# Rotary partners by DMA, natural order of the head dimensions, high parts on ScalarE, and the next pair's maxima one step later

## The chip, the cores and the metric

The kernel runs on 1 core of a Trainium2 chip. Its time is the device time of one execution in microseconds (us). The kernel before took 1520.99 us, the median of 3 runs (1518.43 to 1524.29).

The engines are TensorE (PE; PEld is its weight loads), VectorE (DVE), ScalarE (ACT), GpSimd (POOL) and SyncE (SP), which here only issues DMAs. Each runs its own list of instructions in order and waits on semaphores.

## The reference, cut to what matters

Input x is 2 x 1024 tokens of 256 x 4 values. The program is a token mixer (a causal convolution), a rotary softmax attention with 16 heads of 64 dimensions, a layer of 8 experts, a linear attention and a gated feed-forward part. The change lies in the first attention only:

```
q = jnp.einsum('bsd,hdk->bshk', x, W_Q) + b_Q        # k the same
x_flip = jnp.concatenate([-x[..., n:], x[..., :n]], axis=-1)     # n = 32
return x * cos[None, :, None, :] + x_flip * sin[None, :, None, :]
```

So each of a head's 64 dimensions is turned together with its partner 32 places away. Then come the causal softmax of q k / 8, the product with V and the output projection.

## The kernel before, in words

Heads are worked in 8 pairs: two heads of 64 dimensions fill the 128 partitions. For a pair, PE projects Q and K of all 2048 tokens in 8 units `qk` m = 0 to 7 of 512 tokens (Q and K in turn, line 1617). The rotation of a unit is a chain over four engines, with two buffers for each tile (m % 2):

- ACT adds the bias and puts the unit into `qf` (`evac_qk`, L893).
- DVE swaps the partners into `q_swap` by a stream shuffle within 32 partitions (`swap`, L1173). For that the dimensions stand in another order: partners are 16 partitions apart.
- POOL multiplies `qf` by the cosines into `q_cos` (L713) and `q_swap` by the signed sines (L716); in pair 0 DVE does the latter (L1191).
- DVE adds the two into `q_rot` (`rotated`, L1179).
- POOL rounds `q_rot` to 16 bits into `hi` (L724) and takes the rest into `lo_q` or `lo_k` (L728). In pair 0 DVE takes the rest (L1198).

POOL also sorts the projection weights into that order, scales them and splits them into 16-bit parts (`permute`, L691 to L697).

SP then copies `hi` and `lo` into the operands of the score products by 12 DMAs for each batch of 1024 tokens (`spread`, L560 to L565). The spread of batch b needs the low parts of the units up to m = 4b + 3.

All of this is done for the next pair while the present one is in its softmax, which goes in NS = 24 steps s. Step s: PE makes the scores of step s + 2 and multiplies the probabilities of step s - 2 with V (L1693); ACT takes the exponentials of step s + 1 (L906) and rounds those of step s to 16 bits (L914); DVE takes the low part of step s - 1 (L1220). Beside this, a table written by hand, `BESIDE`, gives each step its units of other work; all engines follow it in the same order:

```
[("shift", 0, 1), ("qk", 1, 4), ("zt", 0, 0)],
```

is step 7: kind, pair (0 the present, 1 the next) and number. `qk` and `v` are projections of the next pair, `max` the score tiles (PE L1652) whose row maxima DVE takes (L1206), `shift` the turning of the finished maxima (DVE L1214, PE L1661, ACT L931, SP L573), `zt` and `out` the transposes (PE L1701, ACT L936) and the output projection (PE L1709, DVE L1230) of the normalised result; DVE inverts the sums (`invert`, L1225) and ACT divides (L924). On each engine the first two units of a step stand ahead of its softmax work, and the others behind.

On DVE, `swap(m)` stands at the end of the step that has qk m, and `rotated(m)` at the end of the second step after. SP's list within a pair is: the loads of the next weights, `place_shift`, w_o, `spread` of batch 0, `spread` of batch 1, `place_shift`. `max` 0 of the next pair (step 11) is the first that needs its spread of batch 0.

Ahead of pair 0 there is a prologue in which nothing else is in flight: the 8 units are projected and rotated one after the other, spread, and 18 score tiles give the first maxima.

## Time and profile before

| | |
|---|---|
| median of the runs | 1520.99 us |
| the profiled execution's own time | 1520.82 us |
| its span on the core | 1518.7 us |
| PE, DVE, ACT, POOL busy over the span | 76%, 68%, 45%, 35% |
| projection and rotation ahead of pair 0 | about 84 to 120 us |
| softmax steps of the 8 pairs | about 144 to 830 us, some 88 us for a pair |
| experts, linear attention, gated part | behind that, untouched by the change |

Times stand in microseconds from the span's start. A row of the timeline gives start, duration, engine and line, what is written from what, and in brackets the idle time of the engine ahead of it with what ended it. Because a pair lasts about 88 us and all pairs alike, one pair (the steps between 425 and 525 us) stands for seven.

### The profile page before, as it was taken

The numbers are of one execution on the slowest core, as the hardware profiler recorded it, in microseconds if no ns is written. First come the engines' busy times: TensorE is split into PE (matmuls) and PEld (weight loads), VectorE is DVE, ScalarE is ACT, GpSimd is POOL, SyncE is SP. The second block draws the span as 40 slices with busy tenths as digits, with TensorE's granted clock in tenths as the row PEclk, the third lists the DMA queues.
The fourth block names the chain that finished last, engine by engine and source line by source line (L and its number), as shares of the span: only waits on it lengthen the run. The fifth ranks groups of instructions, "written<-read, shape, count | busy, mean of one in ns | idle before, by whom it ended". The sixth has DMA issues, their size and how long they took to land.

```text
span 1518.7 us, 34028 instructions
## 1 busy us (share of the span) xinstructions
PE 1159.5 (76%) x11394; PEld 813.9 (54%) x11395; DVE 1032.2 (68%) x2228; ACT 678.5 (45%) x1366; POOL 535.5 (35%) x565
## 2 busy tenths in 40 slices
PE   5866788887788888889787508999918999876675
PEld 5732555565555555555565506777715666533333
DVE  7788878787687876778775641111137888859887
ACT  2331556665565655666667412332314333342222
POOL 7242826548273653827400260000042332201111
PEclk9876999999999999999998558999969999966655
DMA  4523120301212030121200861111030000000000
GB/s 159 172 60 70 46 53 5 85 12 47 55 44 56 5 84 14 47 53 31 58 2 2 279 213 38 33 35 34 22 107 1 0 0 0 1 1 11 14 14 17
DMA packets 72416, 75.26 MB, mean 50 GB/s; under 512 B 35074, under 2 KB 53891, under 8 KB 72163
## 3 DMA queue, kind: packets, MB, share of 16 engines
q1 hardware_dynamic: 69652, 66.42, 16.0%
q0 software_dynamic: 2640, 7.21, 1.4%
q8 instruction: 74, 1.21, 0.4%
q14 instruction: 50, 0.41, 0.1%
HBM read 38.15 MB, written 10.22 MB: 32 GB/s over the span
## 4 chain that ended last, share of the span: by engine, by line
issue 28%; PE 27%; DVE 23%; POOL 7%; DVEq 5%; SPq 4%; ACT 3%; DMA 3%; POOLq 0%; ACTq 0%
DVE row_max L1206 5%; DVE PT_lo L1220 4%; PE banks L1693 3%; PE banks L1652 3%; PE banks L1709 2%; PE banks L1887 2%; PE banks L1675 2%; PE banks L1676 2%; PE banks L1617 2%; DVE AT_lo L1427 1%; POOL hi L724 1%; PE banks L1626 1%; ACT AT_hi L1033 1%; POOL sorted_x L751 1%; DVE Lr L1520 1%
## 5 line engine op out<-in xcount | busy, mean ns | idle before, releaser
L1206 DVE TENSOR_REDUCE row_max<-banks 128x4 f32<-128x512 f32 x288 | 190.8, 683 | 83.7 <-PE banks L1652 61.2
L1220 DVE TENSOR_TENSOR PT_lo<-P,PT_hi 128x1024 f16<-128x1024 f32 (+1 forms) x192 | 217.7, 1137 | 3.4 <-ACT PT_hi L914 3.2
L906 ACT ACTIVATE P<-banks 128x1024 f32<-128x1024 f32 (+1 forms) x192 | 155.9, 812 | 135.5 <-DVE PT_lo L1220 113.7
L1652 PE MATMUL banks<-K,Q 128*128 128x256 f16 (+3 forms) x480 | 126.3, 313 | 86.1 <-DMA XN<-lo_k 39.3
L914 ACT ACTIVATE PT_hi<-P 128x1024 f16<-128x1024 f32 (+1 forms) x192 | 161.1, 839 | 0.3 <-PE banks L1693 0.3
L1675 PE MATMUL banks<-Q,K 128*128 128x512 f16 (+3 forms) x384 | 131.8, 343 | 4.4 <-DMA Qz<-shift 3.2
L1693 PE MATMUL banks<-V_hi,PT_hi 128*128 128x65 f16 x1152 | 131.4, 199 | 3.9 <-DVE PT_lo L1220 3.9
L1693 PE MATMUL banks<-V_lo,PT_hi 128*128 128x64 f16 x1152 | 131.4, 197 | 0.0
L1693 PE MATMUL banks<-V_hi,PT_lo 128*128 128x65 f16 x1152 | 131.1, 198 | 0.0
L1676 PE MATMUL banks<-Qz,XN 128*128 128x512 f16 (+3 forms) x384 | 128.7, 343 | 0.0
L1652 PEld LDWEIGHTS banks<-K,Q 128*128 128x128 f16 x480 | 47.3, 101 | 134.0 <-DVE row_max L1206 63.4
L1693 PEld LDWEIGHTS banks<-V_hi,PT_hi 128*128 128x128 f16 x1152 | 111.2, 101 | 14.2 <-DVE PT_lo L1220 5.4
L1617 PE MATMUL banks<-xnT,w_qk 128*128 128x512 f16 x384 | 105.3, 418 | 17.5 <-issue 8.4
L1693 PEld LDWEIGHTS banks<-V_lo,PT_hi 128*128 128x128 f16 x1152 | 110.2, 102 | 6.2 <-issue 1.7
L713 POOL TENSOR_TENSOR q_cos<-qf,rope 128x512 f32<-128x512 f32 x64 | 89.3, 1395 | 64.8 <-ACT qf L893 64.7
L1693 PEld LDWEIGHTS banks<-V_hi,PT_lo 128*128 128x128 f16 x1152 | 110.3, 100 | 0.0
L782 POOL TENSOR_SCALAR qz<-qkT,cst 128x256 f32<-128x256 f32 x128 | 59.0, 481 | 127.7 <-DVE qkT L1411 127.7
L1815 PE MATMUL banks<-W,xnT 128*128 x368 | 85.5, 385 | 12.4 <-issue 12.4
L716 POOL TENSOR_TENSOR q_swap<-q_swap,rope 128x512 f32<-128x512 f32 x56 | 82.0, 1464 | 28.6 <-DVE q_swap L1173 28.6
L724 POOL TENSOR_SCALAR hi<-q_rot 128x512 f16<-128x512 f32 x64 | 67.6, 1056 | 48.4 <-DVE q_rot L1179 48.4
L1815 PEld LDWEIGHTS banks<-W,xnT 128*128 128x128 f32 x368 | 68.0, 190 | 26.1 <-issue 17.8
L893 ACT ACTIVATE qf<-banks,b_in 128x512 f32<-128x512 f32 x64 | 43.7, 685 | 78.2 <-PE banks L1617 52.3
(259 smaller groups left out, 3040.7 us busy)
## 6 DMA issues: line engine op xcount, KB each, us to landing
W<-in_L_ffn_W SPq DMA_DIRECT2D x16, 1024.0 KB, 10.4
x_in<-in_x SPq DMA_DIRECT2D x16, 512.0 KB, 3.9
K<-hi SPq DMA_DIRECT2D x64, 128.0 KB, 2.3
Q<-hi SPq DMA_DIRECT2D x32, 128.0 KB, 2.3
Q<-lo_q SPq DMA_DIRECT2D x32, 128.0 KB, 2.3
Qz<-hi SPq DMA_DIRECT2D x32, 128.0 KB, 2.3
XN<-lo_k SPq DMA_DIRECT2D x32, 128.0 KB, 2.3
sorted_x<-zeros POOLq DMA_DIRECT2D x23, 128.0 KB, 4.7
```

What stands on the lines that cost most here:

```text
L713: last = nc.gpsimd.tensor_tensor(q_cos[:, m % 2, :], qf[:, m % 2, :], rope[:, 0, t0:t0 + 512], ALU.mult)
L724: nc.gpsimd.tensor_scalar(part, q_rot[:, k % 2, :], 1.0, 0.0, ALU.mult, ALU.add).then_inc(qk_hi_ready, 1)
L906: nc.scalar.activation(P[:, s % 3, 0:w], bank(2 * (s % 2), 2)[:, 0:w], ACT.Exp).then_inc(probs_ready, 1)
L914: nc.scalar.activation(PT_hi[:, s % 3, 0:w], P[:, s % 3, 0:w], ACT.Copy).then_inc(PT_hi_ready, 1)
L1206: nc.vector.tensor_reduce(row_max[:, h, 4 * u:4 * u + 4], bank(at).rearrange("p (c t) -> p c t", c=4), AX.X, ALU.max).then_inc(row_max_rea ...
L1220: nc.vector.tensor_tensor(PT_lo[:, s % 3, 0:w], P[:, s % 3, 0:w], PT_hi[:, s % 3, 0:w], ALU.subtract).then_inc(PT_lo_ready, 1)
L1617: last = nc.tensor.matmul(bank(b), w_qk16[:, k, m % 2, c, :], x[:, c, m // 2 * 512:m // 2 * 512 + 512], start=(c == 0 and k == 0 and x is ...
L1652: last = nc.tensor.matmul(dst, Q2[:, par, h, b * T + q * 128:b * T + (q + 1) * 128], K2[:, par, h, b * T + ks[0] * 128:b * T + (ks[-1] + 1 ...
L1675: nc.tensor.matmul(dst, K2[:, par, h, keys], Q2[:, par, h, queries], start=True, stop=False)
L1676: last = nc.tensor.matmul(dst, Kz[:, par, h, keys], Qz[:, par, h, queries], start=False, stop=True)
L1693: last = nc.tensor.matmul(bank(4 + n % 2)[:, c:c + wide], X[:, s % 3, cols], V[:, par, 8 * b + k, h, 0:wide], start=first, stop=True, skip ...
L1815: nc.tensor.matmul(bank(6 + u)[:, 0:256], gelT[:, u, f, :], W2[:, bass.ds(e, 1), f, :].rearrange("p a f -> p (a f)"), start=(f == 0), stop ...
```

## The change

- The dimensions stay in natural order, so partners are 32 partitions apart. The bias vectors then load by 2 DMAs instead of 16, and POOL no longer sorts weights: it scales Q's in place (one instruction instead of four).
- `swap` moves from DVE to SP: four DMAs of 32 partitions x 512 columns for a unit.
- `hi` moves from POOL to ACT (`rotated_high`), at the end of the third step after the unit's projection; in pair 0 one unit after `rotated`.
- In `BESIDE`, qk 7 goes from step 12 to step 11, and the first maxima of the next pair from step 11 to step 12, three to a step there; in steps 7 and 19 `zt` stands ahead of `shift`.
- ACT's next `evac_qk` into the same buffer waits for the partner's landing where it waited for the rotation.

```
-            [("shift", 0, 1), ("qk", 1, 4), ("zt", 0, 0)],
+            [("zt", 0, 0), ("qk", 1, 4), ("shift", 0, 1)],
...
-            [("max", 1, 0), ("max", 1, 1)],
-            [("qk", 1, 7), ("max", 1, 2), ("max", 1, 3)],
+            [("qk", 1, 7)],
+            [("max", 1, 0), ("max", 1, 1), ("max", 1, 2)],
...
+            def swap(hp, m):
+                sp.wait_ge(qk_biased, NQK * hp + m + 1)
+                if not isinstance(hp, int) or NQK * hp + m > 0:
+                    sp.wait_ge(qk_rotated, NQK * hp + m)
+                alone(sp)
+                for a in (0, 32, 64, 96):
+                    sp.dma_start(q_swap[a ^ 32:(a ^ 32) + 32, m % 2, :], qf[a:a + 32, m % 2, :]).then_inc(partners_swapped[m % 2], 16)
...
+            for m in range(6):
+                swap(0, m)
             spread(0, 0, 0)
+            swap(0, 6)
+            swap(0, 7)
             spread(0, 0, 1)
...
+                    for m in range(5):
+                        swap(hp + 1, m)
                 place_shift(hp, par, 1)
...
+                    swap(hp + 1, 5)
                     spread(hp + 1, 1 - par, 0)
+                    swap(hp + 1, 6)
+                    swap(hp + 1, 7)
                     spread(hp + 1, 1 - par, 1)
...
-                        nc.gpsimd.tensor_scalar(part, q_rot[:, k % 2, :], 1.0, 0.0, ALU.mult, ALU.add).then_inc(qk_hi_ready, 1)
...
+            def rotated_high(hp, m):
+                act.wait_ge(qk_rotated, NQK * hp + m + 2)
...
+                nc.scalar.activation(hi[:, m % 2, m // 2 * 512:m // 2 * 512 + 512], q_rot[:, m % 2, :], ACT.Copy).then_inc(qk_hi_ready, 1)
...
                     evac_beside(hp, par, units[s][2:])
+                    if not last and s - 3 in QK_AT:
+                        rotated_high(hp + 1, QK_AT.index(s - 3))
...
-                nc.vector.stream_shuffle(q_swap[:, m % 2, :], qf[:, m % 2, :], [(r + 16) % 32 for r in range(32)]).then_inc(partners_swapped, 1)
```

PE in step 7 of pair 0, before. L1661 turns the maxima (`shift`), L1617 is qk 4, L1675 and L1676 are scores, L1701 is `zt`:

```order
L1661 MATMUL banks<-cst,top_score 16x128
L1617 MATMUL banks<-xnT,w_qk 128x512 x6
L1675 MATMUL banks<-Q,K 128x512
L1676 MATMUL banks<-Qz,XN 128x512
...
L1701 MATMUL banks<-cst,z 128x128 x4
```

And in the changed kernel, whose line numbers on PE are higher by 9 (L1710 is `zt`, L1626 qk 4, L1670 the maxima):

```order
L1710 MATMUL banks<-cst,z 128x128 x4
L1626 MATMUL banks<-xnT,w_qk 128x512 x6
L1684 MATMUL banks<-Q,K 128x512
L1685 MATMUL banks<-Qz,XN 128x512
...
L1670 MATMUL banks<-cst,top_score 16x128
```

The transposes of z moved ahead of qk 4, and the maxima behind the scores.

ACT in steps 7 and 8 of pair 0, before (P is the exponential, PT_hi its 16-bit part, qf the biased unit, V_hi the evacuated V):

```order
L906 ACTIVATE P<-banks 128x1024
L931 ACTIVATE shift<-banks 16x128
L893 ACTIVATE qf<-banks,b_in 128x512
L914 ACTIVATE PT_hi<-P 128x384
L936 ACTIVATE zT<-banks,b_v 128x512
...
L893 ACTIVATE qf<-banks,b_in 128x512
L914 ACTIVATE PT_hi<-P 128x1024
L898 ACTIVATE V_hi<-banks 128x8x64
```

The same in the changed kernel, where L907 is `rotated_high`, here of unit 3:

```order
L919 ACTIVATE P<-banks 128x1024
L949 ACTIVATE zT<-banks,b_v 128x512
L898 ACTIVATE qf<-banks,b_in 128x512
L927 ACTIVATE PT_hi<-P 128x384
L944 ACTIVATE shift<-banks 16x128
...
L898 ACTIVATE qf<-banks,b_in 128x512
L927 ACTIVATE PT_hi<-P 128x1024
L911 ACTIVATE V_hi<-banks 128x8x64
L907 ACTIVATE hi<-q_rot 128x512
```

Besides the exchange of `shift` and `zt`, the high part of unit 3 now stands behind the evacuation of the first V unit.

SP in pair 0, before, from the placing of the last maxima to the end of the first spread:

```order
L573 DMA Qz<-shift 1x8x128 x2
L590 DMA w_o<-in_L_attn_W_O 128x256
L560 DMA Q<-hi 64x1024
L561 DMA Q<-lo_q 64x1024
L562 DMA K<-hi 64x1024
L563 DMA K<-hi 64x1024
L564 DMA Qz<-hi 64x1024
L565 DMA XN<-lo_k 64x1024
```

The same place in the changed kernel, from the first swap on; x20 are the four DMAs of units 0 to 4, x8 those of 6 and 7, and six rows that stand for the second head are left out:

```order
L553 DMA q_swap<-qf 32x512 x20
L577 DMA Qz<-shift 1x8x128 x2
L600 DMA w_o<-in_L_attn_W_O 128x256
L553 DMA q_swap<-qf 32x512 x4
L564 DMA Q<-hi 64x1024
...
L569 DMA XN<-lo_k 64x1024
L553 DMA q_swap<-qf 32x512 x8
```

Units 6 and 7 are swapped behind the first spread; in the prologue the list is the same without the shift and w_o.

## Rows read from the trace of the kernel before

**Rows 1.** Eight pairs: busy time and instructions (x) by engine, summed over eight stretches.

```profile
sum 703.00, PE 567.08 PEld 392.32 DVE 535.90 ACT 425.25 POOL 332.07; mean PE 70.89 PEld 49.04 DVE 66.99 ACT 53.16 POOL 41.51
```

**Rows 2.** Waits, 150 to 770 us: engine, line, releaser, total us, times, longest.

```profile
PE banks L1652 <- DMA XN<-lo_k: 23.3, 7, 5.2
```

**Rows 3.** Timeline of DVE in steps 2 to 6 of one pair.

```profile
508.12 0.69 DVE L1206 TENSOR_REDUCE row_max<-banks 128x4 f32<-128x512 f32 x1 [0.54 <-PE banks L1652]
...
510.66 0.72 DVE L1173 STREAM_SHUFFLE q_swap<-qf 128x512 f32<-128x512 f32 x1
...
524.39 0.17 DVE L1225 RECIPROCAL inv_sum<-banks 128x4 f32<-128x4 f32 x1
```

**Rows 4.** DVE groups by shape, 150 to 770 us: busy, mean ns, idle before.

```profile
L1220 DVE TENSOR_TENSOR PT_lo<-P,PT_hi 128x896 f16<-128x896 f32 x56 | 78.6, 1403 | 0.0
```

**Rows 5.** The same in the last pair, 790 to 835 us, where POOL is idle.

```profile
L1220 DVE TENSOR_TENSOR PT_lo<-P,PT_hi 128x896 f16<-128x896 f32 x5 | 5.5, 1093 | 2.2 <-ACT PT_hi L914 2.2
```

**Rows 6.** Tile q_swap: duration ns min/median/max, first and last start.

```profile
L1173 DVE STREAM_SHUFFLE q_swap<-qf x64: 715/728/755, 90.0 to 731.7; 128x512 f32<-128x512 f32 x64
...
L1191 DVE TENSOR_TENSOR q_swap<-q_swap,rope x8: 691/916/1515, 90.8 to 116.3; 128x512 f32<-128x512 f32 x8
```

**Rows 7.** POOL groups by shape, 150 to 770 us.

```profile
L724 POOL TENSOR_SCALAR hi<-q_rot 128x512 f16<-128x512 f32 x56 | 60.8, 1085 | 37.0 <-DVE q_rot L1179 37.0
...
L728 POOL TENSOR_TENSOR lo_k<-q_rot,hi 128x512 f16<-128x512 f32 x28 | 39.5, 1410 | 2.3
```

**Rows 8.** Timeline of DVE, step 6 of the pair before that of rows 3.

```profile
436.73 0.17 DVE L1225 RECIPROCAL inv_sum<-banks 128x4 f32<-128x4 f32 x1
```

**Rows 9.** Timeline of PE in steps 7 and 8 of that pair.

```profile
436.87 0.28 PE L1661 MATMUL banks<-cst,top_score 128*16 128x128 f32 x1 [2.07 <-DVE top_score L1214]
...
439.70 0.65 PE L1701 MATMUL banks<-cst,z 128*128 128x128 f32 x4 [0.40 <-ACT shift L931]
...
441.37 0.91 PE L1709 MATMUL banks<-w_o,zT 128*128 128x256 f32 x3 [0.30 <-ACT zT L936]
```

**Rows 10.** Timeline of ACT in steps 6 to 8 of that pair.

```profile
437.02 0.93 ACT L924 ACTIVATE z<-banks,inv_sum 128x64 f32<-128x64 f32 x4 [2.15 <-DVE inv_sum L1225]
...
446.04 0.60 ACT L898 ACTIVATE V_hi<-banks 128x512 f16<-128x512 f32 x1 [0.45 <-PE banks L1626]
```

**Rows 11.** Timeline of SP's queue: the first issue of that pair's spread.

```profile
445.87 0.54 SPq L560 DMA_DIRECT2D Q<-hi  x1
```

**Rows 12.** Chain of waits: its last DMA, from issue to landing.

```profile
454.15 2.31 DMA XN<-lo_k
```

**Rows 13.** Timeline of PE, the first score tile behind that spread.

```profile
456.51 0.29 PE L1652 MATMUL banks<-K,Q 128*128 128x128 f16 x1 [3.97 <-DMA XN<-lo_k]
```

**Rows 14.** Timeline of DVE, the sum of unit 7 (step 14).

```profile
469.51 0.69 DVE L1179 TENSOR_TENSOR q_rot<-q_swap,q_cos 128x512 f32<-128x512 f32 x1
```

**Rows 15.** A stretch behind that wait: PE, PEld, DVE, ACT, POOL busy, PEclk, DMA.

```profile
456.50:459.50 3.00, 2.99 (x32) 2.69 (x33) 2.13 (x3) 0.00 (x0) 2.76 (x3) 0.50 0.00 0
```

**Rows 16.** Line 562, one of a spread's DMAs: issue time ns, and landing.

```profile
L562 SPq DMA_DIRECT2D K<-hi x32: 586/598/2267, 109.5 to 745.3; - x32
...
DMA to landing us min/median/max: 2.3/2.4/4.0
```

**Rows 17.** DMA issues of the page: KB each, median us to landing.

```profile
w_in<-in_L_attn_W_Q SPq DMA_DIRECT2D x16, 64.0 KB, 1.9
```

**Rows 18.** Timeline of SP's queue in the prologue.

```profile
72.66 3.96 SPq L545 DMA_DIRECT2D b_in<-in_L_attn_b_Q  x8
...
81.54 0.43 SPq L549 DMA_DIRECT2D rope<-in_rope  x1
```

**Rows 19.** Timeline of PE in the prologue, the first projections.

```profile
84.23 6.14 PE L1617 MATMUL banks<-xnT,w_qk 128*128 128x512 f16 x20 [1.10 <-DVE xnT L1158]
```

**Rows 20.** Timeline of ACT in the prologue, the first biased units.

```profile
89.11 1.27 ACT L893 ACTIVATE qf<-banks,b_in 128x512 f32<-128x512 f32 x2 [5.39 <-POOL b_in L733]
```

**Rows 21.** Timeline of DVE in the prologue, the first row maxima.

```profile
119.59 1.28 DVE L1206 TENSOR_REDUCE row_max<-banks 128x4 f32<-128x512 f32 x2
```

More of the change, by code:

```diff
@@ L281, in build @@
         v_split = sem("v_split")
-        partners_swapped = sem("partners_swapped")
+        partners_swapped = [sem(f"partners_swapped{k}") for k in range(2)]
         rope_terms_ready = sem("rope_terms_ready")
         qk_rotated = sem("qk_rotated")
+        wq_scaled = sem("wq_scaled")
         qk_hi_ready = sem("qk_hi_ready")
@@ L436, in build @@
             [("v", 1, 3), ("max", 1, 23)]]
+        QK_AT = [s for s in range(NS) for u in BESIDE[s] if u[0] == "qk"]
         AFTER = [("zt", 0, 3), ("out", 0, 6), ("out", 0, 7)]
@@ L539, in _ @@
                 for j, name in enumerate(("L0_attn_b_Q", "L0_attn_b_K")):
-                    v = ins[name].rearrange("(a h) (f q r) -> h q f r a", h=2, f=2, q=2)
-                    for h in range(2):
-                        for q in range(2):
-                            for f in range(2):
-                                p0 = h * 64 + q * 32 + f * 16
-                                sp.dma_start(b_in[p0:p0 + 16, j, :], v[h, q, f]).then_inc(biases_in, 16)
+                    sp.dma_start(b_in[:, j, :], ins[name].rearrange("(a h) k -> (h k) a", h=2)).then_inc(biases_in, 16)
                 sp.dma_start(b_v[:], ins["L0_attn_b_V"].rearrange("(a h) k -> (h k) a", h=2)).then_inc(biases_in, 16)
@@ L686, in permute @@
                 alone(pool)
[L687 to L693 removed]
+                nc.gpsimd.tensor_scalar(w_in[:, 0, :, :], w_in[:, 0, :, :], 1.0 / SCALE, 0.0, ALU.mult, ALU.add).then_inc(wq_scaled, 1)
+                pool.wait_ge(wq_scaled, hp + 1)
                 alone(pool)
[L695 removed]
+                nc.gpsimd.tensor_scalar(w_qk16[:, 0, :, :, :], w_in[:], 1.0, 0.0, ALU.mult, ALU.add).then_inc(wqk_hi_ready, 1)
                 pool.wait_ge(wqk_hi_ready, hp + 1)
[L697 removed]
+                nc.gpsimd.tensor_tensor(w_qk16[:, 1, :, :, :], w_in[:], w_qk16[:, 0, :, :, :], ALU.subtract).then_inc(wqk_permuted, 1)
                 pool.wait_ge(wv_in, 32 * hp + 32)
@@ L894, in evac_qk @@
                                      bias=b_in[:, m % 2, bass.ds(hp, 1)]).then_inc(qk_biased, 1)
+            def rotated_high(hp, m):
+                act.wait_ge(qk_rotated, NQK * hp + m + 2)
+                if m == 0 and (not isinstance(hp, int) or hp > 0):
+                    for b in range(2):
+                        act.wait_ge(operands_stacked[b], 192 * hp)
+                alone(act)
+                nc.scalar.activation(hi[:, m % 2, m // 2 * 512:m // 2 * 512 + 512], q_rot[:, m % 2, :], ACT.Copy).then_inc(qk_hi_ready, 1)
             def evac_v(hp, par, m, b):
@@ L971, in _ @@
                     evac_v(0, 0, m - 1, 3 + m)
+                if m >= 1:
+                    rotated_high(0, m - 1)
+            rotated_high(0, NQK - 1)
             nc.scalar.activation(std[:, 0:1], eps[:, 0:1], ACT.Exp)
@@ L1187, in _ @@
                 if m < NQK:
-                    swap(0, m)
-                    dve.drain()
+                    dve.wait_ge(partners_swapped[m % 2], 64 * (m // 2) + 64)
                     t0 = (m // 2) % 2 * 512
@@ L1244, in pair @@
                 units = beside(first, last)
-                steps = [s for s in range(NS) for u in BESIDE[s] if u[0] == "qk"]
                 for s in range(NS):
@@ L1260, in pair @@
                             split_v(hp + d, 1 - par, k, at)
-                    if not last and s in steps:
-                        swap(hp + 1, steps.index(s))
-                    if not last and s - 2 in steps:
-                        rotated(hp + 1, steps.index(s - 2))
+                    if not last and s - 2 in QK_AT:
+                        rotated(hp + 1, QK_AT.index(s - 2))
                 if last:
```

34 lines of the change are left out of this document (9 added, 25 removed).

## The prediction, made before the changed kernel was run

> **What bounds the kernel now.** I read the busy times by stretch first, then the waits, then the timeline of one pair engine by engine, and last the chain of waits through that pair.
>
> In the eight softmax stretches of 88 us no engine is full: means of PE 71, DVE 67, ACT 53 and POOL 42 us [rows 1]. So what counts is where one waits for another. Three places of a pair bear on this change.
>
> First, steps 2 to 6 are DVE's. It enters the maximum at 508.12 after its last wait and then runs without a gap to the inversion at 524.39 [rows 3]. Within this stand the shuffles of units 1 to 3.
>
> Second, from that inversion a chain leads to the next pair's first maxima. In the pair before, DVE inverts at 436.73 [rows 8]; ACT divides at 437.02 and evacuates the first V unit at 446.04 [rows 10]; the first spread is issued from 445.87 on [rows 11], and its last DMA, issued at 454.15, lands 2.31 later, at 456.46 [rows 12]. That is 19.7 us from inversion to landing. PE's score tile had then waited 3.97 us [rows 13]; over the seven pairs this wait costs PE 23.3 us, 3.3 each [rows 2].
>
> Third, from PE's restart at 456.51 the maxima and the last two rotations go hand over hand, until DVE sums unit 7 at 469.51 to 470.20 [rows 13, 14]: 13.7 us.
>
> In the prologue the biased units begin at 89.11, 5.39 us after ACT was free [rows 20], because the rotation tables are issued only at 81.54, behind 16 small bias DMAs [rows 18]. PE's first product was there much earlier: it starts at 84.23, and 6 of 20 matmuls in 6.14 us are 1.84, so 86.1 [rows 19]. DVE does the rotation loop and only then the maxima, at 119.59 [rows 21].
>
> **What a swap costs now.** A shuffle takes 0.73 us [rows 6], and the next instruction starts 0.62 after it began. Four DMAs replace it. No row shows one of 32 partitions from on-chip memory to on-chip memory. The nearest is a spread's DMA: 0.60 to issue, with some 0.04 between two, and 2.3 to land [rows 16]; so 3 x 0.64 + 2.3 = 4.2 us from the biased unit to the landed partners. A transfer of the same 64 KB from outside lands in 1.9, and a bias DMA is issued every 3.96/8 = 0.49 [rows 17, 18]: below, 3 x 0.49 + 1.9 = 3.4. Above, one issue at its longest, 2.27 for 0.60 [rows 16]: 5.9. I take 4.2. No rotation may be summed earlier than that, plus POOL's product.
>
> **DVE's stretch.** Three shuffles go: 3 x 0.62 = 1.9. The shuffle of unit 0 goes from a stretch in which DVE also waits for PE; half, 0.3. POOL's rounding goes, and DVE suffers under POOL: the low part of 896 columns takes 1.403 us beside POOL and 1.093 in the last pair, where POOL is idle [rows 4, 5]. That is 56 x 0.31 = 17.4 us for this shape, 2.5 for a pair. POOL's rounding is 60.8 of its 332 us, 18% [rows 1, 7], so 0.45 for a pair; with the two other shapes of the low part at most three times that, 1.35. I take 0.8, between the two; at worst it is 0, if POOL's other operations only move into the place. Sum: -3.0.
>
> The Trainium skill ("SBUF — State Buffer", section "SBUF: two separate sides") holds that a VectorE operation with two SBUF inputs and a GpSimd operation reading SBUF exclude each other for a whole instruction, and that others don't contend. The trace agrees: the shuffle, with one input, never takes longer than 0.755 us [rows 6]. By that rule the rounding's whole share goes, 1.35 a pair instead of 0.8, and the sum would be 4 us lower, 1508.
>
> **The chain behind the inversion.** In step 7 PE no longer resumes with the finished maxima at 436.87 but with the transposes of z, which need the division: 437.02 + 0.93 + about 0.1 = 438.1, so +1.2. The wait of 0.40 ahead of the transposes and that of 0.30 ahead of the output projection [rows 9] go, as both inputs are older by then: +0.5 at the V evacuation, since everything between is the same work. Then comes the new order on ACT: unit 3 is rounded behind V. V ends at 446.64 + 0.5 = 447.1; the rounding takes about what that same evacuation of 512 columns takes, 0.60 [rows 10] (bounds 0.5 and 1.1, POOL's 1.085 [rows 7]); handoffs 0.2; POOL's low part 1.2 to 1.4 [rows 7]. That is 449.3, where the spread began at 445.87: +3.4. The swap of unit 4 is not later than that: biased about 1.7 after qk 4's start at 438.7, so 440.4, + 4.2 + 1.5 for its product = 446.1. In this count the swap of unit 5 is issued before the spread and costs nothing. Bounds: +1.4 (rounding done before V, a spread with no long issue) and +5.
>
> **Behind the landing.** Unit 7's projection and a step of scores and V products now stand ahead of PE's wait rather than behind it. What is left for DVE from the landing to the same point is nine maxima at 0.60, three low parts (2.2), two sums (1.2), an inversion and 0.9 until the first tile: 9.8. But units 6 and 7 are swapped behind the spread: unit 6 from 454.75 on, partners there 4.2 later, 2.5 behind the landing, product 1.5 more; DVE would be there at 3.3, so a stop of 0.7. Unit 7, through POOL's four operations, another 0.6, and a low part held up by POOL 0.5. So 11.6 instead of 13.7: -2.1. Bounds: 9.8 and 13.7.
>
> **Step 19.** The transposes of z (0.65 in [rows 9]) now fill a wait for the maxima: -0.6.
>
> ACT's eight roundings (4.8 us a pair) lie in its 35 us of idle time; they cost only where they stand in the chain above. The loads of the bias and POOL's shorter weight work lie under other work in the steady state.
>
> A pair: -3.0 + 3.4 - 2.1 - 0.6 = -2.3. Seven pairs prepare a next one: -16.1.
>
> **The prologue.** The tables are issued 14 x 0.49 = 6.9 earlier and land by 82, so the first unit is biased at 86.2, 2.9 earlier. But its first sum ends at 87 + 4.2 + 0.9 + 0.7 = 93, as before: the gain pays for the latency. From then on two units are in flight, and a round for two is rounding 0.6, bias 0.7, swap 4.2, product 0.92, sum 0.7 and about 0.5 for handoffs = 7.6, or 3.8 each; before it was (116.3 - 90.8)/7 = 3.6 [rows 6]. Units 6 and 7, though, stand behind the first spread in SP's list: 12 x 0.64 = 7.7 us, from 109 to 116.8, where unit 6 could have gone at 109.7. DVE keeps the maxima behind these rotations, so they start near 126.8 instead of 119.59: +7.2. Bounds +4 and +11 (the prices 3.4 and 5.9 of a swap, in the rounds that count).
>
> The sum is -8.9 against the profiled execution's 1520.8: 1512. That execution lies at the median of the runs, 1521.0.
>
> **Rivals.** F, the chain doesn't grow: V and the rounding come without a wait, and the swap is nearer to 3.4. Then it is +1.4, the landing comes 2 us earlier, and PE's wait nearly goes; and with it the slow stretch behind, 456.5 to 459.5, in which the granted clock is 0.50 [rows 15], the lower level of 1.2 GHz, after 3.97 idle us: about 0.9 more. A pair -5.2, in all -36.4 + 7.2: 1492. For it speaks that all terms lean on latencies that may overlap; against it, ACT's order.
>
> S, slower: a late swap stops DVE in order. `rotated` for units 2, 6 and 7 has no slack in my count. If a swap lands x later than 4.2, each stops DVE x longer with the low part behind it, for which ACT's exponentials wait: 3x a pair and 3x in the prologue, so -8.9 + 24x. From x = 0.37 on nothing is gained; from 0.69 on it is slower by over 0.5%; at x = 1, 1536. For it: issues of up to 2.27 us [rows 16], and SP serving everything in order. Against it: medians of 2.3 and 0.60.
>
> N, units 6 and 7 eat up the gain behind the landing: -0.2 a pair, so -1.4 + 7.2: 1527.
>
> **Chances.** Forecast 0.44 (its own range 1503 to 1520, of it 0.26 faster by over 0.5%, 0.18 within), F 0.22, S 0.22, N 0.12 (0.10 within, 0.02 slower). 0.5% is 7.6 us, about the least that a measurement of this kernel can tell from no change. So faster 0.48, same 0.28, slower 0.24. The range reaches into F and to nearly all of S's lower half: 1487 to 1534.
>
> **What would show it.** Right: shuffles gone and DVE's run of steps 2 to 6 shorter by 2 to 3 us; the first spread issued 3 us later behind the inversion; PE's wait for it still some 3 us; 11 to 12 us from landing to the sum of unit 7; first maxima of the prologue near 127. Wrong: sums on DVE that stand idle for POOL's product by a microsecond or more in steps 2 to 10 (S), a wait for the spread under 1 us (F), or a prologue that ends by 122.

## The result, and the profile after

The changed kernel takes 1530.61 us (median of 7 runs, 1524.53 to 1535.71), the kernel before 1522.44 in the same session (7 runs, 1518.43 to 1525.08): ratio 1.0057, 95% interval 1.0032 to 1.0082. It is slower by 8 us, where 9 us less had been forecast; the time lies within the range that was given. The profiled execution of the changed kernel took 1534.35 us (span 1532.5), 3.7 over its median; that of the kernel before took 1520.82, 1.6 under the 1522.44. One execution of run 6 below took 1936.35 us at a granted clock of 0.552, against 0.852 to 0.862 in its other five, and is left out of its median and ratio.

From the page of the kernel after: busy time in us and share of the span by engine, and instructions.

```profile
PE 1164.5 (76%) x11394; PEld 818.7 (53%) x11395; DVE 1021.0 (67%) x2100; ACT 712.9 (47%) x1430; POOL 466.9 (30%) x477
```

DVE lost 64 shuffles of 0.73 us [rows 6], 47 us. In the profile before it was busy for 1032.2 us, so only 11 of the 47 have left it; the rest came back in other instructions.

Where the time went is read from landmarks in the timelines. The prologue is measured from the end of the last transposed tile on DVE to the first row maximum. The next five columns are stretches of a pair: from the last low part of V to the inversion of step 6; on to the first issue of the spread; on to PE's first score tile behind its last issue; on to the third low part of V; on to the fourth. The pair columns are means of six pairs of one execution. Executions of the changed kernel differ by up to 11 us, so a difference of less than about 1 us for a pair can come from the execution alone. "Alone" means one part of the change in the kernel before.

| kernel | prologue | V to inversion | to spread | to score tile | to V 3 | to V 4 | a pair | span |
|---|---|---|---|---|---|---|---|---|
| before | 35.4 | 26.3 | 9.2 | 10.4 | 37.0 | 6.3 | 89.2 | 1518.7 |
| after | 43.5 | 24.8 | 13.2 | 10.6 | 35.3 | 6.3 | 90.1 | 1532.5 |
| 1 table alone | 35.5 | 26.1 | 10.0 | 10.5 | 35.3 | 6.3 | 88.1 | 1512.3 |
| 2 high parts on ACT alone | 36.4 | 25.2 | 11.8 | 10.2 | 39.0 | 6.3 | 92.5 | 1543.5 |
| 3 after, no swaps | 32.2 | 24.3 | 12.2 | 10.2 | 34.0 | 6.3 | 86.9 | 1500.0 |
| 4 no shuffle alone | 33.7 | 25.6 | 9.1 | 10.6 | 38.2 | 6.3 | 89.8 | 1515.7 |
| 5 table and high parts | 36.2 | 25.3 | 12.4 | 10.2 | 34.0 | 6.3 | 88.2 | 1510.8 |
| 6 after, high parts on POOL | 42.3 | 25.6 | 13.3 | 10.2 | 35.8 | 6.3 | 91.2 | 1544.4 |
| 7 after, half the issues | 38.5 | 24.6 | 12.2 | 10.3 | 34.8 | 6.3 | 88.1 | 1511.1 |
| 8 after, prologue's order | 44.0 | 24.7 | 12.9 | 10.3 | 35.5 | 6.3 | 89.7 | 1531.5 |
| 9 as 5, copies moved up | 36.6 | 25.7 | 9.4 | 10.8 | 34.7 | 6.3 | 86.8 | 1501.9 |
| 10 after, copies moved up | 44.0 | 24.5 | 12.5 | 10.4 | 35.4 | 6.3 | 89.0 | 1525.1 |
| 11 both gates open | 39.0 | 24.8 | 11.3 | 10.2 | 34.2 | 6.3 | 86.7 | 1501.0 |
| 12 swap 5 later | 42.6 | 24.8 | 12.7 | 10.1 | 41.3 | 6.3 | 95.1 | 1567.5 |

The two profiles differ by 13.8 us: 8.1 in the prologue, 6 x 0.9 = 5.3 in the six pairs, -2.0 in the first pair's own stretch, 1.3 at the end of the last, and 1.1 elsewhere. At the medians, which lie 8.2 us apart, the pairs together come to about nothing, if the prologue's 8.1 is the same in every execution (an estimate). Within a pair of the profiles, 1.5 us are won up to the inversion and 1.8 behind the score tile, and 4.0 are lost in between, where the spread has to wait.

That stretch in one pair. Timeline of DVE in the kernel after, up to the inversion; it answers [rows 3], where DVE had no wait behind the first.

```profile
519.78 0.69 DVE L1218 TENSOR_REDUCE row_max<-banks 128x4 f32<-128x512 f32 x1 [0.54 <-PE banks L1661]
...
525.17 0.69 DVE L1218 TENSOR_REDUCE row_max<-banks 128x4 f32<-128x512 f32 x1 [1.04 <-PE banks L1661]
526.39 0.69 DVE L1242 TENSOR_TENSOR H<-banks,H 128x512 f32<-128x512 f32 x1 [0.52 <-PE banks L1718]
...
535.04 0.17 DVE L1237 RECIPROCAL inv_sum<-banks 128x4 f32<-128x4 f32 x1
```

Timelines of ACT, POOL and SP's queue in the kernel after, behind that inversion; they answer [rows 10, 11].

```profile
544.50 0.60 ACT L911 ACTIVATE V_hi<-banks 128x512 f16<-128x512 f32 x1 [0.46 <-PE banks L1635]
545.00 0.62 ACT L907 ACTIVATE hi<-q_rot 128x512 f16<-128x512 f32 x1
```

```profile
544.22 1.27 POOL L724 TENSOR_TENSOR q_swap<-q_swap,rope 128x512 f32<-128x512 f32 x1 [2.63 <-DMA q_swap<-qf]
545.70 1.16 POOL L733 TENSOR_TENSOR lo_k<-q_rot,hi 128x512 f16<-128x512 f32 x1 [0.20 <-ACT hi L907]
```

```profile
539.35 3.39 SPq L553 DMA_DIRECT2D q_swap<-qf  x4
...
545.22 2.47 SPq L553 DMA_DIRECT2D q_swap<-qf  x4
547.87 1.53 SPq L564 DMA_DIRECT2D Q<-hi  x1
```

The low part of unit 3, for which the spread waits, has two inputs to wait for in a row: POOL's line, which stands 2.63 us for the landing of swap 4, and the copy on ACT, behind V. Both come at nearly the same time, and the low part ends at 546.86. By then SP is at the four issues of swap 5, which last until 547.69, and the spread goes out at 547.87: 12.8 us behind the inversion, where it was 9.1 [rows 8, 11].

PE's wait for the spread in the kernel after, over the pairs (list of waits, 150 to 780 us), and POOL's wait for swaps beside it; PE's answers [rows 2].

```profile
POOL q_swap L724 <- DMA q_swap<-qf: 96.0, 38, 5.9
...
PE banks L1661 <- DMA XN<-lo_k: 29.5, 7, 5.2
```

The prologue in the kernel after, timeline of DVE: the product of unit 6 and the first maxima, which answer [rows 21].

```profile
123.92 0.69 DVE L1203 TENSOR_TENSOR q_swap<-q_swap,rope 128x512 f32<-128x512 f32 x1 [7.75 <-DMA q_swap<-qf]
...
129.38 1.28 DVE L1218 TENSOR_REDUCE row_max<-banks 128x4 f32<-128x512 f32 x2
```

### The profile page after: what moved, and what is told of

Read it like the earlier page. It is cut to its first block, busy times and chain, and to the rows that moved or that the text cites. A ratio compares the mean times of both kernels' runs of the same rounds, so it can differ in the third digit from the quotient of the medians.

```text
span 1532.5 us, 34165 instructions
## 1 busy us (share of the span) xinstructions
PE 1164.5 (76%) x11394; PEld 818.7 (53%) x11395; DVE 1021.0 (67%) x2100; ACT 712.9 (47%) x1430; POOL 466.9 (30%) x477
## 4 chain that ended last, share of the span: by engine, by line
PE 29%; issue 26%; DVE 22%; SPq 6%; DMA 4%; DVEq 4%; POOL 4%; ACT 4%; POOLq 0%; ACTq 0%
DVE row_max L1218 5%; DVE PT_lo L1232 3%; PE banks L1718 3%; PE banks L1661 3%; PE banks L1626 3%; PE banks L1702 3%; PE banks L1896 2%; SPq L553 2%; PE banks L1684 2%; PE banks L1685 2%; DVE AT_lo L1436 1%; PE banks L1635 1%; DMA q_swap<-qf 1%; POOL sorted_x L756 1%; ACT AT_hi L1051 1%
## 5 line engine op out<-in xcount | busy, mean ns | idle before, releaser
L1232 DVE TENSOR_TENSOR PT_lo<-P,PT_hi 128x1024 f16<-128x1024 f32 (+1 forms) x192 | 231.2, 1207 | 3.4 <-ACT PT_hi L927 3.2
L1661 PE MATMUL banks<-K,Q 128*128 128x256 f16 (+3 forms) x480 | 131.2, 325 | 96.5 <-DMA XN<-lo_k 46.6
L1661 PEld LDWEIGHTS banks<-K,Q 128*128 128x128 f16 x480 | 49.0, 105 | 142.9 <-DVE row_max L1218 66.0
L721 POOL TENSOR_TENSOR q_cos<-qf,rope 128x512 f32<-128x512 f32 x64 | 99.1, 1549 | 63.9 <-ACT qf L898 63.8
L1626 PE MATMUL banks<-xnT,w_qk 128*128 128x512 f16 x384 | 103.3, 413 | 17.4 <-issue 8.2
L1242 DVE TENSOR_TENSOR H<-banks,H 128x512 f32<-128x512 f32 x64 | 44.2, 690 | 61.1 <-PE banks L1718 60.5
L1192 DVE TENSOR_TENSOR q_rot<-q_swap,q_cos 128x512 f32<-128x512 f32 x64 | 70.5, 1102 | 5.8 <-POOL q_swap L724 4.6
## 6 DMA issues: line engine op xcount, KB each, us to landing
W<-in_L_ffn_W SPq DMA_DIRECT2D x16, 1024.0 KB, 10.5
```

What stands on the lines that cost most here:

```text
L721: last = nc.gpsimd.tensor_tensor(q_cos[:, m % 2, :], qf[:, m % 2, :], rope[:, 0, t0:t0 + 512], ALU.mult)
L1232: nc.vector.tensor_tensor(PT_lo[:, s % 3, 0:w], P[:, s % 3, 0:w], PT_hi[:, s % 3, 0:w], ALU.subtract).then_inc(PT_lo_ready, 1)
L1626: last = nc.tensor.matmul(bank(b), w_qk16[:, k, m % 2, c, :], x[:, c, m // 2 * 512:m // 2 * 512 + 512], start=(c == 0 and k == 0 and x is ...
L1661: last = nc.tensor.matmul(dst, Q2[:, par, h, b * T + q * 128:b * T + (q + 1) * 128], K2[:, par, h, b * T + ks[0] * 128:b * T + (ks[-1] + 1 ...
```

## The experiments

The theory after the result was that the swaps by DMA cost what was lost, through SP's list in the pairs and through the prologue. Each run gives a ratio to the kernel before in the same session, whose medians there were 1521.1 (runs 1 to 4), 1520.6 (5 to 8) and 1517.2 us (9 to 12). As these differ, runs of different sessions are compared by their ratios, in us of 1521. The code shown is cut to the lines that matter.

**1. The table alone.**

```
-            [("shift", 0, 1), ("qk", 1, 4), ("zt", 0, 0)],
+            [("zt", 0, 0), ("qk", 1, 4), ("shift", 0, 1)],
...
-            [("max", 1, 0), ("max", 1, 1)],
-            [("qk", 1, 7), ("max", 1, 2), ("max", 1, 3)],
+            [("qk", 1, 7)],
+            [("max", 1, 0), ("max", 1, 1), ("max", 1, 2)],
...
```

> The kernel before with only the new table of steps (maxima of the next pair one step later, transposes of z ahead of the shift). The swap theory (what the change lost, it lost to the swaps that now go by DMA: SP's list ahead of the first spread in each pair, and the prologue): the table alone is worth the 0.6 us of step 19 in each of 7 pairs, so 1518 us, 0.995 to 1.000 of before. The table theory (maxima that start a step later and are packed three to a step are what costs): 1 to 2 us more per pair, 1529 to 1536, ratio 1.005 to 1.009.

Measured: 1512.22 us, ratio 0.9944 (0.9925 to 0.9963). The table is a gain, more than twice the one expected. The maxima begin a step later and PE no longer stands before them: its wait for the spread falls from 23.3 us [rows 2] to this (list of waits, 150 to 770 us).

```profile
PE banks L1652 <- DMA XN<-lo_k: 6.8, 5, 2.1
```

In its profile the gain sits in the third and fifth pairs (88.4 us against 92.1); the other four take 88.0 against 87.8. What sets these two apart is told in the last section; why they gain is not shown.

**2. The high parts on ACT alone.** The hunk of the diff with `rotated_high`, applied to the kernel before; POOL's rounding goes.

> The kernel before with only the high parts of Q and K moved to ScalarE; shuffle, order of dimensions and table as before. Swap theory: POOL's low part comes about 0.5 us sooner (a 1.09 us copy of POOL against 0.62 us on ACT), ACT takes 5 us more in a pair beside others' work: 1516 to 1524, ratio 0.996 to 1.001. The rival (the copy on ACT stands behind the probabilities in ACT's order and holds back the low part, so the spread, and then the exponentials): 1.5 us per pair, 1533, ratio above 1.005.

Measured: 1543.55 us, ratio 1.0149 (1.0121 to 1.0177). The swap theory missed; the rival named the mechanism and only half of its size. POOL's and PE's waits in this kernel (from 150 us to 780 and to 770):

```profile
POOL lo_k L726 <- ACT hi L900: 96.6, 21, 7.9
```

```profile
PE banks L1663 <- DMA XN<-lo_k: 42.9, 7, 6.3
```

The timeline of POOL shows the place: the product of unit 4 ends at 547.25, and then POOL is idle for a copy that ACT makes behind V.

```profile
545.99 1.26 POOL L717 TENSOR_TENSOR q_swap<-q_swap,rope 128x512 f32<-128x512 f32 x1
550.22 1.16 POOL L726 TENSOR_TENSOR lo_k<-q_rot,hi 128x512 f16<-128x512 f32 x1 [2.97 <-ACT hi L900]
```

From inversion to spread it takes 11.8 us instead of 9.2, and the old table has no slack for it: 3.3 us more for a pair. The stretch up to the inversion, in which POOL's rounding is gone and DVE's instructions are the same, is 1.1 shorter.

**3. The swaps left out of the changed kernel.** The swap DMAs and the waits for them go, and the partner product reads the unit itself.

```
-                            pool.wait_ge(partners_swapped[m % 2], 64 * (4 * hp + m // 2) + 64)
-                            last = nc.gpsimd.tensor_tensor(q_swap[:, m % 2, :], q_swap[:, m % 2, :], rope[:, 1, t0:t0 + 512], ALU.mult)
+                            last = nc.gpsimd.tensor_tensor(q_swap[:, m % 2, :], qf[:, m % 2, :], rope[:, 1, t0:t0 + 512], ALU.mult)
...
```

> The changed kernel with the swaps left out: the partner product reads the projection itself, so the rotation's values are not the reference's. What stays: natural order, no shuffle, high parts on ACT, the new table. Swap theory: the prologue gets back its 8 us, and each of the 7 pairs the 4.3 us between the inversion and the spread's landing and more: 1490 to 1500, ratio to before 0.98 to 0.985. The contention theory (VectorE gives the shuffle's time back in its two-input operations that now collide with POOL; the swap itself is hidden in the pairs): only the prologue comes back, 1518 to 1523, ratio 0.998 to 1.001.

Measured: 1497.44 us, ratio 0.9845 (0.9816 to 0.9874), as the swap theory said. The swaps cost the changed kernel 32 us. In the profiles it is 11.3 in the prologue, and 3.2 in each pair (0.5 before the inversion, 1.0 from there to the spread, 0.4 on to the score tile, 1.3 behind it). But from inversion to spread it still takes 12.2 us, so the swaps are not all of what holds the spread.

**4. The shuffle left out of the kernel before.**

```
-                            last = nc.gpsimd.tensor_tensor(q_swap[:, m % 2, :], q_swap[:, m % 2, :], rope[:, 1, t0:t0 + 512], ALU.mult)
+                            last = nc.gpsimd.tensor_tensor(q_swap[:, m % 2, :], qf[:, m % 2, :], rope[:, 1, t0:t0 + 512], ALU.mult)
...
-                        swap(hp + 1, steps.index(s))
...
```

> The kernel before with the shuffle left out: the partner product reads the projection itself (values not the reference's); everything else is as before. This is what the shuffle's 0.73 us x 8 per pair are worth at best, with no swap in their place. Swap theory, by the prediction's own term: 2 to 3 us per pair and 4 to 6 us in the prologue, 1497 to 1504, ratio 0.982 to 0.988. Contention theory: VectorE gives most of it back, 0 to 1 us per pair beside the prologue's 4 to 6: 1510 to 1518, ratio 0.992 to 0.997.

Measured: 1517.55 us, ratio 0.9971 (0.9952 to 0.9990): the least gain that the contention theory allowed. With no shuffle at all and nothing in its place, a pair is no shorter (89.8 against 89.2). The stretch up to the inversion gives 0.7 us. Timeline of DVE in this kernel, in the steps of [rows 3]: it now waits for PE in two more places, and the stretch's three sums take 3.5 us, where they took 2.8 before.

```profile
506.90 1.15 DVE L1173 TENSOR_TENSOR q_rot<-q_swap,q_cos 128x512 f32<-128x512 f32 x1
...
509.62 0.69 DVE L1199 TENSOR_REDUCE row_max<-banks 128x4 f32<-128x512 f32 x1 [0.56 <-PE banks L1643]
510.84 0.69 DVE L1223 TENSOR_TENSOR H<-banks,H 128x512 f32<-128x512 f32 x1 [0.52 <-PE banks L1700]
...
516.66 1.64 DVE L1173 TENSOR_TENSOR q_rot<-q_swap,q_cos 128x512 f32<-128x512 f32 x1
...
520.16 0.17 DVE L1218 RECIPROCAL inv_sum<-banks 128x4 f32<-128x4 f32 x1
```

The stretch behind the score tile is 1.1 us longer here; PE's waits for the spread are too (28.6 us against 23.3), but what makes it longer is not shown.

**5. Table and high parts, with the shuffle.** Runs 1 and 2 in one kernel: the changed kernel with the swap by DMA and the natural order undone.

> The kernel before with the new table and the high parts on ScalarE, so the changed kernel with only the swap by DMA and the natural order undone. Alone the table gave -8.5 us and the copies on ACT +22.7. The interaction theory (the copies on ACT cost time only because the old table's maxima start one step after the spread can be issued; with the new table that step hides them, and the changed kernel lost its time to the swaps alone): the kernel without swaps plus the 4 us that the shuffle was worth, 1498 to 1506, ratio 0.985 to 0.990. The additive rival (the copies on ACT cost their 3 us per pair whatever the table): -8.5 + 22.7, 1535, ratio 1.009, and then the changed kernel's loss is the copies' and not the swap's.

Measured: 1516.49 us, ratio 0.9986 (0.9969 to 1.0003). Both theories missed, on either side. The new table takes in most of what the copies cost (25 us less than run 2), but not all (6 more than run 1): the spread is still issued 12.4 us behind the inversion. Run 3, without any swap, is 21 us faster than this one, though the shuffle alone was worth 4 (run 4). Between the two stand the shuffle and the natural order with POOL's shorter weight work; the natural order was not run by itself.

**6. The high parts back on POOL in the changed kernel.**

```
+                        nc.gpsimd.tensor_scalar(part, q_rot[:, k % 2, :], 1.0, 0.0, ALU.mult, ALU.add).then_inc(qk_hi_ready, 1)
...
-                        rotated_high(hp + 1, QK_AT.index(s - 3))
...
```

> The changed kernel with the high parts back on GpSimd; swaps by DMA and the new table stay. Additive rival: the changed kernel less 22.7 us, 1508, ratio 0.991. Interaction theory: little or nothing, as the low part of unit 3 stands behind the landing of swap 4 on GpSimd in either case, and GpSimd gets 8.7 us of work back per pair: 1524 to 1536, ratio 1.002 to 1.010.

Measured: 1547.20 us, ratio 1.0179 (1.0143 to 1.0214), slower than either expected. With the swaps, the copy is dear on POOL as well: its line stands 89.6 us for swaps (150 to 780 us), and the copies come on top. The additive rival is refuted: the copies cost 23 us when they go to ACT beside the shuffle, and 19 when they go back to POOL beside the swaps.

**7. Two DMAs per swap instead of four.** Rows 0 to 63 are exchanged with rows 64 to 127, which are not the partners.

```
-                for a in (0, 32, 64, 96):
-                    sp.dma_start(q_swap[a ^ 32:(a ^ 32) + 32, m % 2, :], qf[a:a + 32, m % 2, :]).then_inc(partners_swapped[m % 2], 16)
+                for a in (0, 64):
+                    sp.dma_start(q_swap[a ^ 64:(a ^ 64) + 64, m % 2, :], qf[a:a + 64, m % 2, :]).then_inc(partners_swapped[m % 2], 16)
...
```

> The changed kernel with two DMAs per swap in place of four, of the same bytes (rows 0 to 63 against rows 64 to 127, so the two heads are exchanged in place of the two halves of each head, and the values are not the reference's). The theory of SP's list (swaps 4 and 5 stand ahead of the first spread, and each of their issues takes 0.6 us): 2 to 2.5 us less per pair and 3 to 5 us less in the prologue, 1508 to 1514, ratio 0.991 to 0.996. The rival (the landing of about 2 us counts and the stop of GpSimd's line behind it, not the issues): at most 0.5 us per pair and 2 in the prologue, 1524 to 1530, ratio 1.002 to 1.006.

Measured: 1513.65 us, ratio 0.9958 (0.9935 to 0.9980), as the theory of SP's list said. The bytes are the same, and 15 us go; in the profiles 5.0 in the prologue and 2.0 in each pair. From inversion to spread it is 12.2 us, as without any swap. The DMAs of the swap in this kernel, issue time in ns and landing:

```profile
L553 SPq DMA_DIRECT2D q_swap<-qf x128: 461/564/1210, 89.3 to 719.7; - x128
...
DMA to landing us min/median/max: 2.2/2.3/3.4
```

The landing is not what this run saves, as it takes 0.3 us longer. But two issues fewer, some 1.3 us, shorten two things at once, SP's list and each swap's own way from its first issue to its last; which of the two counts for more is not told apart.

**8. The prologue's order.**

```
-            for m in range(6):
+            for m in range(NQK):
                 swap(0, m)
             spread(0, 0, 0)
-            swap(0, 6)
-            swap(0, 7)
```

> The changed kernel with swaps 6 and 7 of the prologue ahead of the first spread (two lines of SP's list exchanged). If the prologue's loss is that VectorE stands 7.8 us at unit 6 behind the twelve issues of the spread: first maximum 5 to 7 us sooner than 129.4, 1523 to 1526, ratio 1.001 to 1.003. The rival (the maxima wait for the first spread anyway, which now starts 5 us later): the same as the changed kernel, 1529 to 1532.

Measured: 1532.00 us, ratio 1.0078 (1.0051 to 1.0106): no gain, as the rival said. DVE no longer stands 7.75 us at unit 6, and waits 6.42 for PE instead, whose spread is now issued from 118.69 instead of 112.05. Timeline of DVE:

```profile
128.97 1.29 DVE L1216 TENSOR_REDUCE row_max<-banks 128x4 f32<-128x512 f32 x2 [6.42 <-PE banks L1659]
```

So the idle time seen at unit 6 is not by itself what makes the prologue longer. That all which SP must issue before the maxima counts, 32 swap DMAs and the spread in one list, fits this and run 7, in which half the issues brought 5 us; it was not tried by itself.

**9. As run 5, with the copies moved up in ACT's order.**

```
+                    if not last and s - 3 in QK_AT:
+                        rotated_high(hp + 1, QK_AT.index(s - 3))
                     evac_beside(hp, par, units[s][:2])
                     high(hp, s, first)
                     evac_beside(hp, par, units[s][2:])
-                    if not last and s - 3 in QK_AT:
-                        rotated_high(hp + 1, QK_AT.index(s - 3))
```

> The kernel before with the new table and the high parts on ScalarE (as in the fifth run), but the copy of a unit stands first behind the exponentials of its step, ahead of the projections' evacuations and the rounding of P. The theory of ACT's order: from an inversion to the first spread it took 9.2 us before and 12.5 us in the fifth run, because the copy of unit 3 stands behind V's evacuation while GpSimd is idle; moved up, 2.5 to 3 us come back in each of 7 pairs, 1494 to 1502, ratio 0.983 to 0.988. The rival (ACT stops in the new place for the sum of VectorE, or the exponentials of the next step are the path): within 4 us of the fifth run, 1513 to 1520.

Measured: 1506.30 us, ratio 0.9930 (0.9906 to 0.9955). ACT's order is the gate: from inversion to spread it is 9.4 us again, 3.0 less, as expected. The time lies between the two ranges expected: the gain in the end, 8.5 us against run 5, is less than half of 7 x 3.0, as the stretches around give back 1.6 a pair.

**10. The changed kernel with the copies moved up.** The same edit.

> The changed kernel with the copies moved up in ACT's order in the same way. The theory of two gates side by side (the copy on ACT, and the swaps on SP's list): the landing of swap 4 and the issues of swap 5 hold the low part and the first spread at nearly the same time, so 0 to 0.5 us per pair: 1526 to 1531, ratio 1.003 to 1.007. The additive rival (2.6 us per pair of the copy's place come back): 1512, ratio 0.994.

Measured: 1530.37 us, ratio 1.0082 (1.0059 to 1.0105): no gain over the changed kernel's 1.0057, as the theory of two gates said. (Its profiled execution is its fastest, 3.4 us under the median, so its row in the table looks better than that.) Timelines of ACT, POOL and SP's queue in this kernel: the copy is there early, and POOL's line waits for swap 4 all the same, and SP for its issues of swap 5.

```profile
537.10 0.61 ACT L907 ACTIVATE hi<-q_rot 128x512 f16<-128x512 f32 x1
```

```profile
539.72 1.27 POOL L724 TENSOR_TENSOR q_swap<-q_swap,rope 128x512 f32<-128x512 f32 x1 [2.64 <-DMA q_swap<-qf]
540.95 1.16 POOL L733 TENSOR_TENSOR lo_k<-q_rot,hi 128x512 f16<-128x512 f32 x1
```

```profile
540.72 2.47 SPq L553 DMA_DIRECT2D q_swap<-qf  x4
543.37 0.51 SPq L564 DMA_DIRECT2D Q<-hi  x1
```

**11. Both gates open.** The edit of run 9, and partners on neighbouring rows, so that two DMAs make a swap; POOL sorts the weights while it scales them, in two instructions.

```
-    dim = s
+    dim = s % 2 * 32 + s // 2
...
-                for a in (0, 32, 64, 96):
-                    sp.dma_start(q_swap[a ^ 32:(a ^ 32) + 32, m % 2, :], qf[a:a + 32, m % 2, :]).then_inc(partners_swapped[m % 2], 16)
+                for f in range(2):
+                    sp.dma_start(q_swap[1 - f:128:2, m % 2, :], qf[f:128:2, m % 2, :]).then_inc(partners_swapped[m % 2], 16)
```

> The changed kernel with both gates opened: the copies moved up on ACT, and two DMAs per swap in place of four. For this the two halves of a head lie on even and odd rows, GpSimd sorts the weights into that order as it did before, and a swap is even rows to odd and odd to even (the computation is the reference's). Theory of two gates: both gains come together, 3 to 4 us per pair and 5 in the prologue less than the changed kernel: 1500 to 1508, ratio 0.986 to 0.992. The rival (the landing of the swaps holds the chain alone): what half the issues gave by themselves, 1512 to 1516. If rows at a step of two make a DMA dearer, it is slower than that.

Measured: 1503.13 us, ratio 0.9901 (0.9877 to 0.9925), as the theory of two gates said. It is the whole computation and beats both kernels. So does run 9, which keeps the shuffle: 0.9930 (0.9906 to 0.9955), and the two intervals overlap. That the swap by DMA beats the shuffle, even with both waits open, is therefore not shown. From inversion to spread it is 11.3 us, less than in the changed kernel, but still more than the 9.4 of run 9. PE waits little for the spread (list of waits, 150 to 770 us):

```profile
PE banks L1669 <- DMA XN<-lo_k: 9.8, 7, 1.8
```

**12. Swap 5 behind the first spread.**

```
-                    swap(hp + 1, 5)
                     spread(hp + 1, 1 - par, 0)
+                    swap(hp + 1, 5)
```

> The changed kernel with swap 5 behind the first spread in SP's list. If only the place in the list counts, the spread is issued 1.2 us sooner (its low part is there at 546.9 and it was issued at 547.9) and nothing else moves: 1521 to 1524, ratio 1.000 to 1.002. If the swap's landing counts as much (unit 5 now waits for twelve issues of the spread, some 8 us, with GpSimd, ACT and VectorE in order behind it): slower by 1 to 3 us per pair, 1538 to 1552, ratio 1.01 to 1.02.

Measured: 1569.13 us, ratio 1.0334 (1.0310 to 1.0359): slower, beyond the bound of the second theory. The spread goes out 0.5 us sooner, and the stretch behind the score tile is 6.0 us longer, because DVE, in order, stands at the sum of unit 5.

```profile
581.76 1.62 DVE L1192 TENSOR_TENSOR q_rot<-q_swap,q_cos 128x512 f32<-128x512 f32 x1 [9.79 <-POOL q_swap L724]
```

This is rival S of the prediction, a late swap that stops DVE. In the changed kernel itself that wait comes to 4.6 us in all, four times 1.16, each at the sum of unit 5; SP's order there keeps it short, at the price of the spread.

## Why the prediction was wrong, step by step

The sum of a pair was -2.3 and is +0.9 in the profiles, 3.2 us off. At the medians the seven pairs together, forecast at -16.1, come to about nothing (the estimate above). The prologue was right in size.

- **DVE's stretch: forecast -3.0, measured -1.5. This is the step that failed most.** The shuffles were counted as 1.9 us, and 0.3 for unit 0, that simply go. Run 4 takes them away alone, and the stretch shortens by 0.7. DVE was not alone on the path there: close behind it stands PE. The stretch in four pairs before, after and in run 4 (the first, second, fourth and sixth of the table; sum of the stretches, DVE's busy time, and its mean):

```profile
sum 99.21, DVE 89.05; mean DVE 22.26
```

```profile
sum 93.28, DVE 75.76; mean DVE 18.94
```

```profile
sum 95.96, DVE 80.57; mean DVE 20.14
```

DVE's work in the stretch fell by 3.3 us, as much as the forecast had it. But the stretch fell by 1.5 (24.8 to 23.3), because DVE's idle time rose from 2.5 us to 4.4: in the rows shown above it waits for PE 0.54, 1.04 and 0.52 us, where it waited once (0.54) before. In run 4 the idle time rose to 3.8.

The other term, -0.8 for the contention with POOL, came about in this stretch, and was more than undone behind it. Run 2, in which the rounding leaves POOL, shortens the stretch by 0.9 in the same four pairs, with the idle time unchanged. The two low parts of 896 columns of the stretch took 1.686 us each before and take 1.079 after (DVE groups by shape, 499.70 to 524.38 us before, 511.75 to 535.03 after):

```profile
L1220 DVE TENSOR_TENSOR PT_lo<-P,PT_hi 128x896 f16<-128x896 f32 x2 | 3.4, 1686 | 0.0
```

```profile
L1232 DVE TENSOR_TENSOR PT_lo<-P,PT_hi 128x896 f16<-128x896 f32 x2 | 2.2, 1079 | 0.0
```

Over all the pairs, though, the low part of 896 columns took 1.403 us before [rows 4] and 1.518 after, and the sums 0.879 before in the mean and 1.131 after. The two groups after, by DVE (150 to 770 us), the first by shape, the second not:

```profile
L1232 DVE TENSOR_TENSOR PT_lo<-P,PT_hi 128x896 f16<-128x896 f32 x55 | 83.5, 1518 | 0.0
```

```profile
L1192 DVE TENSOR_TENSOR q_rot<-q_swap,q_cos 128x512 f32<-128x512 f32 x56 | 63.3, 1131 | 4.7 <-POOL q_swap L724 4.6
```

POOL's rounding had left, 61 us of it [rows 7], and what DVE suffers beside POOL rose. With the table alone and POOL's rounding still there, the low parts of all shapes already took 1.250 in the mean (150 to 770 us) against 1.168 before; in run 4, 1.123. So how much of POOL's time falls beside DVE's two-input operations changes with the order of the work; POOL's busy time, by which the prediction had scaled it, does not tell it. The figure drawn from the Trainium skill ("SBUF — State Buffer", section "SBUF: two separate sides"), 1508 us, rested on the same scaling and is further off. That section has VectorE's two-port modes contend as well, which the prediction's "others don't contend" leaves out. That two-input operations on DVE and POOL's work slow each other these rows agree with (1.686 and 1.079 us for the same operation).

- **The chain behind the inversion: forecast +3.4, measured +4.0 to the first issue.** The copy of unit 3 behind V, counted as the gate, was one: 2.6 us in run 2. The sentence that the swap of unit 5 is issued before the spread and costs nothing was wrong. Its issues last until 547.69, and the low part was there at 546.86, 11.8 us behind the inversion where the prediction had counted 12.6. With half the issues the stretch is 1.0 shorter (run 7), and moving the copy up gives nothing in the total while the swaps stand there (run 10).

- **Behind the landing, with step 19: forecast -2.7, measured -1.8.** The table alone gives 1.8, without any swap: the order of the steps does this, as the prediction said. But in its profile that is 0.9 in four pairs and 3.6 in the third and fifth. At the point that the prediction counted to, the ninth maximum behind the spread, it is 13.1 us in the mean of six pairs, not 11.6. The swaps take 1.0 of it (12.1 in run 3). Rival N, in which the gain here is eaten up, is near in size: the 13.6 before became 13.1. But the stops counted for the late swaps of units 6 and 7 (0.7 and 0.6) do not show: DVE never waits there for POOL's product. What was counted too low is the time beside POOL: three low parts and two sums, 3.9 us in the sum, take 6.6. In one pair (timeline of DVE), one of each:

```profile
565.02 2.17 DVE L1232 TENSOR_TENSOR PT_lo<-P,PT_hi 128x896 f16<-128x896 f32 x1
...
567.72 1.04 DVE L1192 TENSOR_TENSOR q_rot<-q_swap,q_cos 128x512 f32<-128x512 f32 x1
```

The sign "11 to 12 us from landing to the sum of unit 7" came to 10.1, but says little, as that sum now stands a step earlier, ahead of the last three of the nine maxima.

- **PE's wait for the spread: forecast some 3 us a pair, measured 29.5/7 = 4.2.** It grew with the chain.

- **A swap: forecast 4.2 us from the biased unit to the partners, bounds 3.4 to 5.9.** Issues and landings in the kernel after:

```profile
L553 SPq DMA_DIRECT2D q_swap<-qf x256: 507/590/1577, 89.6 to 742.3; - x128
...
DMA to landing us min/median/max: 1.9/2.0/4.0
```

The last of four issues starts some 1.8 us behind the first and lands 2.0 later, so some 3.8 as a rule (an estimate): the size is right. In the pair shown unit 4 took 4.9 from its first issue (539.35) to POOL's restart (544.22), as its four issues took 3.39. What the price leaves out is a place in SP's list: unit 5 was biased at 543.10, but SP issues it only behind the shift and w_o, from 545.22.

- **The prologue: forecast +7.2, measured +8.1.** The size is right. The wait of units 6 and 7 behind the spread, its main reason, is there, 7.75 us at unit 6, but run 8 shows that to remove it gains nothing, because the spread itself then comes 6.6 us later. So the size is in part luck.

Rival S had the direction, but not the mechanism: DVE stood still at a late sum for 4.6 us in all. The gain was lost instead to waits for PE in DVE's stretch, to SP's list and the copy on ACT ahead of the spread, and to longer operations beside POOL behind it.

TensorE's clock was not told apart from these. PE's mean granted clock over the six pairs was 0.95 before and 0.93 after, partly the level of 1.2 GHz (0.50) and mostly that of 2.4 GHz (1.00), and PE's busy time in a pair 73.5 and 74.1 us. What the lower level cost was not tried.

## What to carry to other kernels

An instruction removed from the engine that seems to own a stretch is worth what the next engine lets through: look how far behind the second engine stands before counting its time as gained. When a contention is taken away in one stretch, ask where the other engine's work goes instead. When work moves to a queue that already has transfers on a critical path, count every issue that it puts ahead of them; here the number of DMAs mattered, and not their bytes. And where two engines feed one operation, open both waits at once: in the changed kernel one alone gave nothing (run 10), the other 1.0% (run 7), and both 1.6% (run 11).
